# Moving the values' projection behind the second query head's in a two-layer transformer kernel

## What was changed

The list of steps is reordered, and `proj2, proj3` stand behind `proj6, proj7` in it. The weights' chunks are loaded in the new order (keys, queries of head 0, queries of head 1, values, queries of heads 2 and 3), and the waits on the count of filled projections are renumbered by `nth`. VectorE's low part of the values becomes a step of its own, `vlow0`. Ahead of the loop, one pause step follows each second query projection. Three memsets of constants go from VectorE's program to GpSimd's, ahead of its first step.

```diff
 ORDER = """
-av0 wo0 qk8 low4 low5 qk9 low6 av1 low7 av2 wo1 av3 qk10 qk11 qk12 av4 av5 low8 av6 wo2 wo3 av7 low9 low10 qk13 low11
...
-av24 low23 av25 qk27 av26 qk28 av27 w2 qk29 av28 qk30 low24 qk31 low25 low26 av29 proj0 low27 proj1 w3 out4 out5 av30
-low28 low29 av31 av32 av33 av34 proj2 low30 low31 proj3 proj4 proj5 av35 av36 av37 av38 av39 w4 proj6 proj7 qknext0 w5
-proj8 vturn0 proj9 qknext1 qknext2 proj10 proj11 lownext0 qknext3 lownext1 qknext4 out6 lownext2 lownext3 out7 qknext5
-qknext6 qknext7
+av0 av1 qk8 wo0 low4 low5 qk9 wo1 qk10 low6 qk11 low7 av2 av3 av4 low8 qk12 low9 low10 wo2 wo3 av5 av6 qk13 qk14 qk15
...
+qk26 qk27 low24 av24 av25 av26 qk28 av27 av28 qk29 w2 av29 qk30 qk31 low25 low26 proj0 proj1 low27 out4 out5 w3 av30
+low28 low29 av31 av32 av33 low30 proj4 av34 proj5 low31 av35 av36 av37 proj6 proj7 w4 av38 av39 w5 proj2 proj3 qknext0
+proj8 vlow0 qknext1 proj9 vturn0 qknext2 out6 proj10 lownext0 proj11 qknext3 lownext1 qknext4 lownext2 lownext3 out7
+qknext5 qknext6 qknext7
 """
-AHEAD_KINDS = ("w", "proj", "vturn", "qknext", "lownext")
+AHEAD_KINDS = ("w", "proj", "vlow", "vturn", "qknext", "lownext")
...
 def first_steps():
     first_chunks = [("w", c) for c in range(W_RING)]
-    return first_chunks + [s for s in STEPS if s[0] in AHEAD_KINDS and s not in first_chunks]
+    steps = []
+    for s in STEPS:
+        if s[0] in AHEAD_KINDS and s not in first_chunks:
+            steps.append(s)
+            if s[0] == "proj" and s[1] >= 4 and s[1] % NB:
+                steps += [("pause", 0)] * (max(ACT_LAG, DVE_LAG) - 1)
+    return first_chunks + steps
+
+SEQUENCE = (0, 2, 3, 1, 4, 5)
+
+def nth(f):
+    return NB * SEQUENCE.index(f // NB) + f % NB
...
-                src = a["w1"][g, c] if c < NCHUNK else a["wo1"][g, c - NCHUNK]
+                src = a["w1"][g, SEQUENCE[c]] if c < NCHUNK else a["wo1"][g, c - NCHUNK]
...
                 ring_free("proj", f, g)
+                c = SEQUENCE.index(c)
                 if b == 0:
                     pe.wait_ge(w_split, g * CHUNKS + (c + 1))
...
-            nc.vector.memset(k0h[:].bitcast(F32), 0.0).then_inc(cleared, 1)
-            nc.vector.memset(k0l[:].bitcast(F32), 0.0).then_inc(cleared, 1)
-            nc.vector.memset(keep["araw"][:, 2 * DT + FT - 1, :], 0.0).then_inc(cleared, 1)
...
-                dve.wait_ge(proj_filled, gg * NFILL + (f + 1))
+                dve.wait_ge(proj_filled, gg * NFILL + (nth(f) + 1))
...
-                dve.wait_ge(proj_filled, gg * NFILL + (3 + b))
+                dve.wait_ge(proj_filled, gg * NFILL + (nth(2 + b) + 1))
...
                 if kind == "proj" and i not in (2, 3):
-                    if i == 4:
-                        low_v(0, g + 1)
-                        low_v(1, g + 1)
                     rope(i, g)
+                elif kind == "vlow":
+                    low_v(0, g + 1)
+                    low_v(1, g + 1)
...
+            nc.gpsimd.memset(k0h[:].bitcast(F32), 0.0).then_inc(cleared, 1)
+            nc.gpsimd.memset(k0l[:].bitcast(F32), 0.0).then_inc(cleared, 1)
+            nc.gpsimd.memset(keep["araw"][:, 2 * DT + FT - 1, :], 0.0).then_inc(cleared, 1)
             pool.wait_ge(cleared, 3)
```

More of the change, by code:

```diff
@@ L1121 @@
 ORDER = """
-av0 wo0 qk8 low4 low5 qk9 low6 av1 low7 av2 wo1 av3 qk10 qk11 qk12 av4 av5 low8 av6 wo2 wo3 av7 low9 low10 qk13 low11
-qk14 qk15 av8 qk16 av9 qk17 low12 low13 low14 av10 out0 av11 av12 av13 low15 low16 out1 qk18 av14 av15 w0 low17 av16
-qk19 av17 qk20 av18 qk21 low18 low19 av19 w1 qk22 out2 av20 low20 qk23 av21 low21 out3 qk24 low22 av22 qk25 av23 qk26
-av24 low23 av25 qk27 av26 qk28 av27 w2 qk29 av28 qk30 low24 qk31 low25 low26 av29 proj0 low27 proj1 w3 out4 out5 av30
-low28 low29 av31 av32 av33 av34 proj2 low30 low31 proj3 proj4 proj5 av35 av36 av37 av38 av39 w4 proj6 proj7 qknext0 w5
-proj8 vturn0 proj9 qknext1 qknext2 proj10 proj11 lownext0 qknext3 lownext1 qknext4 out6 lownext2 lownext3 out7 qknext5
-qknext6 qknext7
+av0 av1 qk8 wo0 low4 low5 qk9 wo1 qk10 low6 qk11 low7 av2 av3 av4 low8 qk12 low9 low10 wo2 wo3 av5 av6 qk13 qk14 qk15
+low11 av7 av8 av9 low12 qk16 qk17 low13 low14 av10 out0 out1 w0 low15 qk18 low16 qk19 av11 av12 av13 low17 qk20 low18
+av14 w1 av15 qk21 av16 av17 low19 av18 av19 qk22 qk23 out2 low20 low21 qk24 av20 av21 av22 out3 low22 qk25 low23 av23
+qk26 qk27 low24 av24 av25 av26 qk28 av27 av28 qk29 w2 av29 qk30 qk31 low25 low26 proj0 proj1 low27 out4 out5 w3 av30
+low28 low29 av31 av32 av33 low30 proj4 av34 proj5 low31 av35 av36 av37 proj6 proj7 w4 av38 av39 w5 proj2 proj3 qknext0
+proj8 vlow0 qknext1 proj9 vturn0 qknext2 out6 proj10 lownext0 proj11 qknext3 lownext1 qknext4 lownext2 lownext3 out7
+qknext5 qknext6 qknext7
 """
```

## What the kernel has to compute

```python
q = (hidden_states @ wq.T).reshape(bsz, q_len, H, HD).transpose(0, 2, 1, 3)
k = (hidden_states @ wk.T).reshape(bsz, q_len, KV, HD).transpose(0, 2, 1, 3)
v = (hidden_states @ wv.T).reshape(bsz, q_len, KV, HD).transpose(0, 2, 1, 3)
q = q * cos + _rotate_half(q) * sin
k = k * cos + _rotate_half(k) * sin
scores = jnp.einsum('bhqd,bhkd->bhqk', q, repeat(k)) / math.sqrt(HD)
scores = scores * scale + causal
probs = softmax(scores)
attn = jnp.einsum('bhqk,bhkd->bhqd', probs, repeat(v))
return attn @ wo.T
```

## Baseline

| what | before |
|---|---|
| median of 3 runs | 1674.4 us (1673.59 to 1675.1) |
| the profiled execution | 1673.05 us |
| its span | 1671.3 us |
| TensorE (PE) busy | 1486.8 us, 89% |
| VectorE (DVE) busy | 1134.8 us, 68% |
| ScalarE (ACT) busy | 690.2 us, 41% |
| GpSimd (POOL) busy | 950.1 us, 57% |

### Its profile

One profiled execution on the slowest core, in us unless ns is written; L12 is line 12 of the kernel. 1 busy time (PEld: TensorE's weight loads), 2 busy tenths in 40 slices (PEclk: granted clock), 3 DMA queues, 4 the chain that ended last, 5 costly groups with the idle time before them and its releaser, 6 DMA issues. The chain is left out here.

```text
span 1671.3 us, 29693 instructions
## 1 busy us (share of the span) xinstructions
PE 1486.8 (89%) x9743; PEld 1100.1 (66%) x9743; DVE 1134.8 (68%) x1867; ACT 690.2 (41%) x1387; POOL 950.1 (57%) x808
## 2 busy tenths in 40 slices
PE   5788999999767997997998988988988988789999
PEld 4443444447556876876876866866867866578887
DVE  6887788604548759769759768768768778553233
ACT  4434556681243443443343353344343443232221
POOL 4087999800266666666666666666576575153341
PEclk9999999999898999999999999999999999989999
DMA  6440000000226626526527527527527527522101
GB/s 132 58 75 2 2 2 3 2 2 13 62 42 131 119 57 133 118 51 137 120 44 142 117 47 149 109 52 146 104 53 149 99 53 142 116 61 63 38 15 51
DMA packets 356000, 125.87 MB, mean 75 GB/s; under 512 B 331757, under 2 KB 338125, under 8 KB 355901
## 3 DMA queue, kind: packets, MB, share of 16 engines
q1 hardware_dynamic: 355922, 124.83, 36.7%
HBM read 37.56 MB, written 2.10 MB: 24 GB/s over the span
## 5 line engine op out<-in xcount | busy, mean ns | idle before, releaser
L1796 POOL TENSOR_SCALAR ph<-pexp,rinv 128x1024 f16<-128x1024 f32 (+7 forms) x256 | 230.7, 913 | 204.6 <-DVE rinv L1723 204.6
L1603 ACT ACTIVATE pexp<-ps,negm 128x768 f32<-128x768 f32 (+3 forms) x224 | 177.7, 794 | 244.2 <-DVE negm L1686 242.1
L1697 DVE SCALAR_TENSOR_TENSOR pexp<-pexp,rinv,ph 128x1024 f16<-128x1024 f32 (+7 forms) x256 | 253.6, 998 | 11.9 <-POOL ph L1796 6.1
L72 PE MATMUL ps<-xth,wh 128*128 128x512 f32 (+1 forms) x552 | 222.2, 402 | 5.1 <-POOL wl L2175 2.1
L72 PE MATMUL ps<-kth,qth 128*128 128x512 f32 (+2 forms) x352 | 144.1, 409 | 91.0 <-POOL qtl L1767 50.8
L74 PE MATMUL ps<-xth,wl 128*128 128x512 f32 (+1 forms) x552 | 217.7, 394 | 0.0
L73 PE MATMUL ps<-xtl,wh 128*128 128x512 f32 (+1 forms) x552 | 217.4, 394 | 0.0
L1686 DVE TENSOR_REDUCE negm<-ps 128x1 f32<-128x768 f32 (+3 forms) x224 | 181.7, 817 | 37.1 <-PE ps L1504 36.7
L72 PE MATMUL ps<-pth,vh 128*128 128x256 f16 x576 | 158.1, 275 | 11.8 <-DMA ptl<-pexp 11.8
L1746 POOL TENSOR_TENSOR rot<-rot,raw 128x512 f32<-128x512 f32 x80 | 113.9, 1429 | 92.8 <-ACT rot L1560 80.9
L719 ACT ACTIVATE pt<-ps 128x512 f32<-128x512 f32 x226 | 131.3, 597 | 72.8 <-PE ps L510 46.6
(11 more groups left out here) (228 smaller groups left out, 3349.1 us busy)
## 6 DMA issues: line engine op xcount, KB each, us to landing
raw<-in_w SPq DMA_DIRECT2D x48, 256.0 KB, 2.8
raw<-in_wo SPq DMA_DIRECT2D x32, 256.0 KB, 2.7
qstack<-qpart SPq DMA_DIRECT2D x40, 128.0 KB, 5.3
raw<-in_gate_main SPq DMA_DIRECT2D x10, 256.0 KB, 2.6
raw<-in_up_main SPq DMA_DIRECT2D x10, 256.0 KB, 2.8
raw<-in_down_main SPq DMA_DIRECT2D x10, 256.0 KB, 2.6
resid<-in_x SPq DMA_DIRECT2D x4, 512.0 KB, 5.2
pth<-ph SPq DMA_TRANSPOSE x128, 3.5
```

The costliest lines, as they stand in the source:

```text
L72: pe.matmul(out, lh, rh, start=first, stop=False)
L1603: nc.scalar.activation(of_head(pexp, n), src, ACT.Exp, bias=negm[:, n:n + 1], accum_out=rowsum[:, n:n + 1]).then_inc(exp_ready, 1)
L1697: nc.vector.scalar_tensor_tensor(out=low_of_head(i), in0=of_head(pexp, i), scalar=rinv[:, i:i + 1], in1=of_head(ph, i), op0=ALU.mult, op1= ...
L1796: nc.gpsimd.tensor_scalar(of_head(ph, m), of_head(pexp, m), rinv[:, m:m + 1], 1.0, ALU.mult, ALU.mult).then_inc(ph_ready, 1)
```

## A guess before measuring

TensorE was taken to bound the stage, losing time only in waits: 1674.4 - 5 (ahead of the loop) - 24 (queries' waits) - 0.6 (memsets) + 1 (order) is about 1645 us, 1624 to 1667 us 8 times in 10.

## Timing with the edit

Run time went down by 1.7%.

The changed kernel takes 1646.2 us (median of 4 runs, 1642.73 to 1649.65) against 1674.75 us for the kernel before, which ran beside it: a ratio of 0.9831, 95% interval 0.9809 to 0.9852. It is faster by 1.7%.

What follows compares the result with a forecast made beforehand.

Steps and rivals of the forecast that it cites:

- The gap ahead of a group's first scores is filled: In the loop, the moved values' projection covers TensorE's waits for rotated queries: 22 to 26 us of 44.3 us saved.
- the later wait, for the third head's queries: At each boundary between groups, this second wait is hardly covered, since the distance from queries to scores stays the same.
- The reordered steps can act either way: In the loop, reordering may shorten or lengthen the 35.0 us of waits for the exponential; about 1 us given back.
- Nearly all of 5.31 us is covered ahead of the loop: Ahead of the loop, 5.4 us of values' products cover TensorE's wait for the queries' low part; 5 us saved.
- The memsets: Ahead of the norm, the first memsets leave VectorE, worth about 0.6 us.
- The strongest way to a slower time: Values' steps and later transposes delay first scores' maxima and next products 5 us per group: about 1685 us; slower 0.08.

## Looking back

### Why the time came out as predicted, for half of the reasons given

The predicted 1645 us met the measured 1646.2 us (ratio 0.9831, 0.9809 to 0.9852), but that it came so close is luck: the sum held by errors that cancel. The gain has two causes. One is the values' projection filling a wait of TensorE for the rotated queries. The other, at least as large, is the new order of the score and value steps inside a group, which the prediction had entered with 1 us of loss. Against 1674.1 us of the kernel before, the kernel took 1658.1 us with the new order of those steps alone (ratio 0.9903) and 1664.5 us with the values' move alone (0.9954). With both and no other reordering it took 1646.2 us, against 1676.75 us beside it (0.9818).

**The gap ahead of a group's first scores is filled: right in kind, too large in size.** The prediction took 22 to 26 us out of 44.3 us of waits for the low part of the queries, put down to seven boundaries of 6.3 us. That figure held one wait of 8.39 us of the first group, ahead of the loop's own boundaries:

```profile
505.35 0.76 PE L72 MATMUL ps<-kth,qth 128*128 128x512 f32 x1 [8.39 <-POOL qtl L1767]
```

Without it there were 36.0 us in 14 waits, two of about 2.6 us at each boundary, and the values' products can fill only the first: 17.6 us, which is what the values' move by itself took away. That the later wait, for the third head's queries, would hardly change was right for that kernel (7 waits, 18.4 us); in the changed kernel, with the other steps reordered too, it grew to 3.67 us each, so 10.3 us are left of the gain on these waits.

**"The reordered steps can act either way", with 1 us given back: this step failed.** The waits for the exponential fell from 39.0 to 22.2 us. With the new order of a group's score and value steps alone they were 24.5 us, with everything else of the change but that order 39.2, so the order of scores, low parts and value products made the difference. The chain is visible in the kernel before. Its timeline of TensorE, VectorE and ScalarE shows the mask product that ends a score of 768 columns (L1504), the low parts (L1697), the maximum of that score (L1686), the exponential (L1603) and TensorE's next score:

```profile
772.07 0.23 PE L1504 MATMUL ps<-masku,identb 128*128 128x128 bf16 x1
...
770.74 3.12 DVE L1697 SCALAR_TENSOR_TENSOR pexp<-pexp,rinv,ph 128x768 f16<-128x768 f32 x3
773.78 0.94 DVE L1686 TENSOR_REDUCE negm<-ps 128x1 f32<-128x768 f32 x1
...
774.76 0.90 ACT L1603 ACTIVATE pexp<-ps,negm 128x768 f32<-128x768 f32 x1 [4.18 <-DVE negm L1686]
...
775.81 0.50 PE L72 MATMUL ps<-kth,qth 128*128 128x512 f32 x1 [1.56 <-ACT pexp L1603]
```

VectorE has 3.12 us of low parts ahead of the maximum, which starts 1.5 us after the score has ended (772.30 to 773.78). ScalarE waits 4.18 us for that maximum, and TensorE waits 1.56 us for the score bank that the exponential frees. At other times VectorE itself waited for scores. Its row in the view of waits, 512 to 1400 us, before and then with the new order of those steps alone:

```profile
DVE negm L1686 <- PE ps L1504: 30.1, 60, 1.1
```

```profile
DVE negm L1686 <- PE ps L1504: 10.4, 18, 1.1
```

The two engines starved each other in turns; with the new order VectorE finds more of its scores ready. The values' move pulls the other way: alone it raised the exponential's waits from 39.0 to 46.4 us and those for the transposes from 11.8 to 16.7. Which of the moved score and value steps matters most was not tried.

**"Nearly all of 5.31 us is covered ahead of the loop": wrong, that stretch grew by 4.5 us**, from 76.0 to 80.5. With the first group's steps put back to the old order it was 77.3 us, with the values' move alone 77.5. So moving the values gained nothing there and cost next to nothing, and some 3 us came with the other reordered steps. The 5.31 us for the low part ahead of the first scores are gone, but TensorE now waits in front of projections, for a PSUM bank that comes free only when a rotated half has been swapped out of it (rot), and for the third head's weights (wl). The waits before, with the values' move alone, and after:

```profile
464.90 0.50 PE L72 MATMUL ps<-xth,wh 128*128 128x512 f32 x1 [1.34 <-ACT rot L1560]
```

```profile
464.68 0.80 PE L72 MATMUL ps<-xth,wh 128*128 128x512 f32 x1 [5.55 <-ACT rot L1575]
```

```profile
466.52 0.50 PE L72 MATMUL ps<-xth,wh 128*128 128x512 f32 x1 [2.86 <-ACT rot L1575]
...
476.38 0.79 PE L72 MATMUL ps<-xth,wh 128*128 128x512 f32 x1 [4.10 <-ACT rot L1575]
...
486.28 0.76 PE L72 MATMUL ps<-xth,wh 128*128 128x512 f32 x1 [2.60 <-POOL wl L1748]
```

That is 1.34 + 5.31 = 6.65 us before, 5.55 with the values' move alone and 9.56 after. Behind these waits stand the rotations. VectorE takes its steps in order, and the halves follow each other through two buffers. Before, the values' steps stood between the keys' rotation and the first query's, and in that time VectorE did the second key half's subtraction (L1639):

```profile
456.23 1.02 DVE L1639 TENSOR_TENSOR rot<-rot 128x512 f32<-128x512 f32 x1
```

After, the first query's cosine product (L1643) is next in line, waits for the first key half to leave its buffer, and holds the second key half's subtraction (L1651) behind it:

```profile
464.55 0.69 DVE L1643 SCALAR_TENSOR_TENSOR rot<-ps,raw 128x512 f32<-128x512 f32 x1 [7.72 <-POOL ktl L1779]
465.16 0.68 DVE L1651 TENSOR_TENSOR rot<-rot 128x512 f32<-128x512 f32 x1
```

With the values' move alone this wait is the same, though the stretch took 77.5 us:

```profile
462.71 0.69 DVE L1643 SCALAR_TENSOR_TENSOR rot<-ps,raw 128x512 f32<-128x512 f32 x1 [7.69 <-POOL ktl L1779]
```

The rest of the growth shows in the further waits of the changed kernel, 4.10 us ahead of the values' second half and 2.60 us for the third head's weights, whose split stands behind `proj7` in the new list and ahead of `proj6` in the old one. Which of the other reordered steps brings them was not tried.

**The time of the products themselves was not in the sum.** In the loop's stretch the waits above shrank by 26.3 us (16.8 + 10.3 + 0.7 - 1.5), the stretch by 33.3. The busy time of TensorE, for the same instructions, fell from 851.3 to 844.4 us, and these 6.9 us are the rest. The granted clock is not their cause. A single wait can be followed by a lower clock, as in these windows of the kernel before (length, busy time and count for PE, PEld, DVE, ACT, POOL, then the granted clock of TensorE):

```profile
850.00:856.00 6.00, 6.00 (x28) 4.61 (x26) 3.68 (x5) 2.42 (x4) 4.61 (x5) 1.00 0.12 44
856.00:858.70 2.70, 0.20 (x1) 0.00 (x0) 0.31 (x1) 2.32 (x4) 2.62 (x4) 1.00 0.04 5
858.70:861.00 2.30, 2.27 (x6) 1.70 (x6) 1.38 (x2) 1.51 (x4) 1.34 (x2) 0.54 0.41 109
861.00:864.00 3.00, 3.00 (x14) 2.28 (x13) 2.26 (x4) 0.37 (x1) 2.41 (x2) 0.78 0.00 0
```

After the idle 2.5 us the clock is near its lower level of 1.2 GHz, half of full speed: products of 512 columns start 0.43 us apart instead of 0.23, until the clock is back some 3 us later. The Trainium skill, "TensorE: Matmul & The Clock Gate", section "What's actually happening", says that the array's clock is gated by how busy it has recently been; the 0.54 behind this wait agrees. But by the trace's record of the granted clock it was at the lower level for 31.5 us of the whole stretch before and for 35.0 us after, so it gave nothing back. What shortened the products is not shown. The profile models their ends, and its waits in this stretch became fewer, 45 instead of 63, so part of the 6.9 us may be time around a wait that counts as busy.

**The memsets: right.** TensorE's idle time ahead of the norm's first transpose went from 9.63 to 8.81 us, 0.8 us against the 0.6 predicted. It did not last: the second key half's products start 17.1 us after the start of the stretch (452.45 - 435.36) instead of 15.7 (449.67 - 433.94), at a granted clock of 0.62 instead of 0.73 there. This is the other part of the 4.5 us, and it stays when the first group's steps are put back (17.0 us there).

The strongest way to a slower time, the values' steps among the next group's scores costing 5 us in every group, did come, but small: with the values' move alone, TensorE's wait for an exponential among the next group's first scores is 1.08 us at each of the seven boundaries, where before it was 0.25 us on average. In the changed kernel that wait is gone, and the third head's is 1.04 us longer (3.67 instead of 2.63).

Put together: the prediction had -5 ahead of the loop, -24 in it for the queries, +1 for the order and -0.6 for the memsets, 1645.8 us in sum; the runs show +4.5, -10.3, -16.8 for the exponential's waits, +1.5 for the transposes' and -6.9 for shorter products, whose cause stays open.

### What to carry to other kernels

A wait on the busiest engine is filled by independent work that is put into its place, but only once per wait: count the waits of one period and see which of them the moved work stands ahead of, instead of dividing a total that holds the first period too. When a list of steps is reordered, price the whole reordering from the waits of the engines behind the bounding one; here an order in which two engines no longer took turns in waiting for each other gave at least as much as the move that named the change. A prologue with the same steps has other limits than the loop, so read it by itself. And before you put a leftover down to the clock, add up how long the clock was low in both kernels.

### What the runs showed of the hardware that was not expected

Waits of the same length were not always followed by the lower clock. In the loop of the kernel before, TensorE had 14 waits of 2.49 to 2.63 us for rotated queries; at the end of 9 of them, or up to 1.4 us behind it, the clock fell to half for 3.4 us, and after the other 5 it stayed at full speed. With the new order of the score and value steps and the values' move and no other reordering, seven such waits of 2.63 us are left, and at one of them the clock fell. That kernel spent 10.6 us of its loop's stretch at the lower clock, the kernel before 31.5 us and the changed kernel 35.0. It had 12.6 us more waits than the changed kernel there (73.8 against 61.2) and 7.8 us less busy time for the same products (836.6 against 844.4). So the sum of the waits alone did not tell which of two such kernels is faster: both took 1646.2 us.
